# Transposing quantised weights with TensorE and VectorE in place of transposing transfers

**Profile.** One profiled execution on the slowest core, in us unless ns is written; L12 is line 12 of the kernel. 1 busy time (PEld: TensorE's weight loads), 2 busy tenths in 40 slices (PEclk: granted clock), 3 DMA queues, 4 the chain that ended last, 5 costly groups with the idle time before them and its releaser, 6 DMA issues.

```text
span 2970.9 us, 40876 instructions; the slowest of 8 cores (2942.8 to 2970.9 us)
## 1 busy us (share of the span) xinstructions
PE 2291.2 (77%) x13256; PEld 1097.3 (37%) x13256; DVE 1832.0 (62%) x1996; ACT 1449.0 (49%) x1880; POOL 79.1 (3%) x152
## 2 busy tenths in 40 slices
PE   2677777777577688888588888888897478888887
PEld 2444445455233344444242222222222134444443
DVE  4999988898265677777343333333312377777775
ACT  5566666676321333333235777777782123333322
POOL 1000000000000000000000000000001000000000
PEclk8688888888789799999799999999998789999999
DMA  6545444544549211110360000000004811111111
GB/s 136 120 111 125 129 121 107 134 104 104 171 149 107 70 43 43 43 43 29 99 200 12 16 16 12 16 12 16 15 17 153 277 56 36 43 43 43 43 36 50
DMA packets 211081, 230.12 MB, mean 77 GB/s; under 512 B 110456, under 2 KB 171256, under 8 KB 210112
## 3 DMA queue, kind: packets, MB, share of 16 engines
q1 hardware_dynamic: 196704, 172.95, 21.2%
q0 software_dynamic: 14176, 54.55, 7.7%
HBM read 171.64 MB, written 59.51 MB: 78 GB/s over the span
## 4 chain that ended last, share of the span: by engine, by line
PE 40%; DVE 28%; issue 14%; DMA 8%; ACT 5%; SPq 3%; DVEq 1%; POOLq 0%; POOL 0%; ACTq 0%
PE PS L733 11%; PE PS L773 5%; PE PS L833 4%; DVE fcol L1427 3%; PE PS L848 3%; DVE hq L1475 3%; PE PS L849 3%; DVE hid L1423 2%; PE PS L541 2%; DMA xr_scr<-b_x 2%; ACT b_p L1155 2%; PE PS L809 2%; DMA xin<-xr_scr 2%; DMA xr_scr<-xout 2%; PE PS L704 2%
## 5 line engine op out<-in xcount | busy, mean ns | idle before, releaser
L704 PE MATMUL PS<-wgate,xqT 128*128 128x512 bf16 (+1 forms) x1536 | 556.9, 370 | 64.0 <-DVE hid L1423 44.8
L1155 ACT ACTIVATE b_p<-PS 128x1024 bf16<-128x1024 f32 x512 | 511.4, 1033 | 143.7 <-PE PS L833 129.6
L705 PE MATMUL PS<-wup,xqT 128*128 128x512 bf16 (+1 forms) x1536 | 555.7, 370 | 0.0
L1088 ACT ACTIVATE silu<-PS 128x512 f32<-128x512 f32 x192 | 107.1, 559 | 539.0 <-PE PS L705 539.0
L733 PE MATMUL PS<-wdown,hqT 128*128 128x512 bf16 x1408 | 345.7, 410 | 25.0 <-ACT hqT L1098 25.0
L704 PEld LDWEIGHTS PS<-wgate,xqT 128*128 128x128 bf16 x1536 | 152.8, 100 | 234.5 <-issue 101.0
L1233 DVE SCALAR_TENSOR_TENSOR xout<-PS,xout 128x512 f32<-128x512 f32 x64 | 41.7, 689 | 299.1 <-PE PS L733 260.7
L733 PEld LDWEIGHTS PS<-wdown,hqT 128*128 128x128 bf16 x1408 | 146.9, 105 | 211.6 <-issue 73.9
L773 PE MATMUL PS<-b_xnT,b_wqk 128*128 128x512 bf16 x512 | 182.4, 390 | 52.1 <-DVE b_t L1500 51.8
L848 PE MATMUL PS<-b_p,b_v 128*65 128x512 bf16 x512 | 197.1, 385 | 33.1 <-DVE b_pv L1523 27.5
L705 PEld LDWEIGHTS PS<-wup,xqT 128*128 128x128 bf16 x1536 | 152.8, 99 | 149.0 <-issue 15.1
(11 more groups left out here) (197 smaller groups left out, 3941.2 us busy)
## 6 DMA issues: line engine op xcount, KB each, us to landing
xin<-xr_scr SPq DMA_DIRECT2D x32, 512.0 KB, 4.0
xout<-xr_scr SPq DMA_DIRECT2D x32, 512.0 KB, 3.3
b_x<-xr_scr POOLq DMA_DIRECT2D x32, 512.0 KB, 5.0
qstage<-wg SPq DMA_DIRECT2D x11, 1024.0 KB, 7.4
qstage<-wu SPq DMA_DIRECT2D x11, 1024.0 KB, 6.5
wdown<-wdT_scr SPq DMA_DIRECT2D x4, 2816.0 KB, 17.7
wgate<-wgT_scr SPq DMA_DIRECT2D x10, 1024.0 KB, 13.2
wup<-wuT_scr SPq DMA_DIRECT2D x10, 1024.0 KB, 13.9
```

What stands on the lines that cost most here:

```text
L704: pe.matmul(g, xT[:, kc * 128:(kc + 1) * 128], m.WG[:, a:a + cols], start=(kc == 0), stop=(kc == 7))
L705: i = pe.matmul(u, xT[:, kc * 128:(kc + 1) * 128], m.WU[:, a:a + cols], start=(kc == 0), stop=(kc == 7))
L1088: ac.activation(out=m.SIL[k % 2][:, 0:cols], in_=m.bankf(2 * (k % 2), cols), func=AF.Silu).then_inc(S["f_silu"], 1)
L1155: ac.activation(out=m.P[g % 4][:], in_=m.pairf(2 * (g % 2)), func=AF.Exp, scale=0.125).then_inc(S["b_exp"], 1)
```

**Old kernel.**

| what | before |
|---|---|
| time, median of 3 runs | 2994.22 us (2970.05 to 3038.17) |
| time of the profiled execution | 2972.41 us |
| its span, slowest core (1) | 2970.9 us |
| busy over the span: PE, DVE, ACT, POOL | 77%, 62%, 49%, 3% |
| DMA packets, of them under 512 B | 211081, 110456 |
| granted TensorE clock, cores 0 to 7 | 0.901 to 0.909 |

**Reference program.**

```python
def fp4_quant_dequant(x):                      # blocks of 16 along the last dim
    scale = max(max(abs(xb)) / 6, 1e-12)
    return GRID[searchsorted(MID, abs(xb / scale))] * sign(xb) * scale

def fp4_linear(x, w):                          # w is [out, in]
    return einsum('bsk,nk->bsn', fp4_quant_dequant(x), fp4_quant_dequant(w))

# attn_a, by chunk and head
A = solve_triangular(eye - A0, eye)            # unit lower triangular inverse
v = A @ v;  k_cumdecay = A @ (k_beta * decay_exp)
# then a scan over chunks:
v_new = v_i - kcd_i @ S
o_i = k_i * de @ S + attn @ v_new
S = chunk_total_decay * S + (k_i * dw).T @ v_new

x = x + attn_a(layernorm(x))
x = x + ffn(layernorm(x));  x = x + attn_b(layernorm(x));  x = x + ffn(layernorm(x))
```

**Patch.** The two transposing transfers of each quantised block are gone. TensorE transposes each half of a block with up to eight 128 x 128 transposes into PSUM bank 4 or 5, after its preparation step in rounds 1, 2, 4 and 5 of a pass, and VectorE copies the bank into the staging tile, in two places of its pass. The SP queue waits for the two copies and writes the staging tile to HBM as before. To have banks 4 and 5 free, both products of a Newton round now use banks 2 and 3. The transposed U, which had been put into banks 2 and 3, goes to banks 4 and 5 and waits for the copies.

```diff
@@ -82,7 +82,7 @@
     "a_mv", "a_nb", "a_n2", "a_cols", "a_beta", "a_kn", "a_kb", "a_kd", "a_kde", "a_vb", "a_um", "a_y0", "a_at",
     "a_res",
 
-    "q_in0", "q_in1", "q_in2", "q_t", "q_sq", "q_done", "q_tr0", "q_tr1", "q_out0", "q_out1",
+    "q_in0", "q_in1", "q_in2", "q_t", "q_sq", "q_done", "q_tr", "q_ev", "q_out0", "q_out1",
 
     "f_xin", "f_rin", "f_out", "f_w0", "f_w1", "f_w2", "f_w3", "f_w4", "f_w5", "f_wd0", "f_wd1",
     "f_gu", "f_xTpe", "f_hTpe", "f_dn",
@@ -281,19 +281,12 @@
     load(2)
     for i in range(NQ + 1):
         if i < NQ:
-            src, w, dst = tasks[i]
             sp.wait_ge(S["q_done"], i + 1)
             if i + 3 < NQ:
                 load(i + 3)
-            if i >= 2:
-                sp.wait_ge(S["q_out%d" % (i % 2)], 16 * (i // 2))
-            for two in range(2):
-                out = m.QT[i % 2][:, 0:2 * w].rearrange("p (c q) -> p c q", q=256)
-                sp.dma_start_transpose(out=out[:, :, two * 128:two * 128 + 128],
-                                       in_=m.QOUT[i % 2][:, two * w:two * w + w]).then_inc(S["q_tr%d" % (i % 2)], 16)
         if i:
             _, w, dst = tasks[i - 1]
-            sp.wait_ge(S["q_tr%d" % ((i - 1) % 2)], 32 * ((i - 1) // 2 + 1))
+            sp.wait_ge(S["q_ev"], 2 * i)
             sp.dma_start(out=dst, in_=m.QT[(i - 1) % 2][:, 0:2 * w].rearrange("p (c q) -> p c q", q=256)
                          ).then_inc(S["q_out%d" % ((i - 1) % 2)], 16)
     barrier(sp, m, 1)
@@ -562,10 +555,11 @@
         i.then_inc(S["a_atpe"], 1)
     for half in range(2):
         pe.wait_ge(S["a_um"], 2 * n + half + 1)
-        pe.wait_ge(S["wt_ac"], 17) if n == 0 else pe.wait_ge(S["a_z"], 12 * n)
-        pe.matmul(m.bankf(2 + half), m.CST["neye"][:], m.CST["eye8"][:, 0:512], start=True, stop=False)
+
+        pe.wait_ge(S["q_ev"], 4 * n + 1 + half)
+        pe.matmul(m.bankf(4 + half), m.CST["neye"][:], m.CST["eye8"][:, 0:512], start=True, stop=False)
         for h in range(4 * half, 4 * half + 4):
-            i = pe.matmul(hs(m.bankf(2 + half), h % 4), hs(m.UM, h), eye[:], start=False, stop=(h % 4 == 3))
+            i = pe.matmul(hs(m.bankf(4 + half), h % 4), hs(m.UM, h), eye[:], start=False, stop=(h % 4 == 3))
         i.then_inc(S["a_utpe"], 1)
     yield
 
@@ -641,6 +635,25 @@
     yield
 
 
+def pe_quantised(pe, m, r):
+
+    S, i, two = m.S, r // 2, r % 2
+    w = m.qtasks()[i][1]
+    pe.wait_ge(S["q_done"], i + 1)
+    if r >= 2:
+        pe.wait_ge(S["q_ev"], r - 1)
+    for c in range(w // 128):
+        a = two * w + c * 128
+        k = pe.transpose(hs(m.bankb(4 + two), c), m.QOUT[i % 2][:, a:a + 128], m.CST["eye128"][:])
+    k.then_inc(S["q_tr"], 1)
+
+
+def quantised_tiles(t, j):
+
+    i = {1: 2 * t + 1, 2: 2 * t + 1, 4: 2 * t + 2, 5: 2 * t + 2}.get(j, -1)
+    return [2 * i + (j in (2, 5))] if 0 <= i < NQ else []
+
+
 def pe_attn_a(pe, m):
 
     S, eye = m.S, m.CST["eye128"]
@@ -664,13 +677,14 @@
                         i = pe.matmul(hs(b, h % 4), hs(Y, h), hs(m.UTM, h), start=False, stop=(h % 4 == 3))
                     i.then_inc(S["a_zpe"], 1)
             next(prep, None)
+            for r in quantised_tiles(t, j):
+                pe_quantised(pe, m, r)
             if 0 <= t < NT:
                 for half in range(2):
+
                     k = 12 * t + 2 * j + half
                     pe.wait_ge(S["a_z"], k + 1)
-                    if t and j == 0:
-                        pe.wait_ge(S["a_yu"], 12 * t)
-                    b = m.bankf(4 + half)
+                    b = m.bankf(2 + half)
                     pe.matmul(b, eye[:], Y[:, half * 512:(half + 1) * 512], start=True, stop=False)
                     for h in range(4 * half, 4 * half + 4):
                         i = pe.matmul(hs(b, h % 4), hs(m.RZ, h), hs(Y, h), start=False, stop=(h % 4 == 3))
@@ -974,7 +988,7 @@
         ac.wait_ge(S["a_utpe"], 2 * n + half + 1)
         if n:
             ac.wait_ge(S["a_zpe"], 12 * n)
-        ac.copy(out=m.UTM[:, half * 512:(half + 1) * 512], in_=m.bankf(2 + half)).then_inc(S["a_ut"], 1)
+        ac.copy(out=m.UTM[:, half * 512:(half + 1) * 512], in_=m.bankf(4 + half)).then_inc(S["a_ut"], 1)
     yield
 
 
@@ -1038,7 +1052,7 @@
                 for half in range(2):
                     k = 12 * t + 2 * j + half
                     ac.wait_ge(S["a_ype"], k + 1)
-                    ac.copy(out=Y[:, half * 512:(half + 1) * 512], in_=m.bankf(4 + half)).then_inc(S["a_yu"], 1)
+                    ac.copy(out=Y[:, half * 512:(half + 1) * 512], in_=m.bankf(2 + half)).then_inc(S["a_yu"], 1)
             next(seq, None)
         for _ in prep:
             pass
@@ -1276,7 +1290,7 @@
             own.mark(v.scalar_tensor_tensor(out=src, in0=sq, scalar=QC0, in1=src, op0=ALU.add, op1=ALU.add))
             yield
             if k >= 2:
-                v.wait_ge(S["q_tr%d" % (k % 2)], 32 * (k // 2))
+                v.wait_ge(S["q_tr"], 2 * (k - 1))
             else:
 
                 v.wait_ge(S["wt_pe"], 17)
@@ -1288,6 +1302,24 @@
                                    op1=ALU.mult).then_inc(S["q_done"], 1)
             v.wait_ge(S["q_done"], k + 1)
             yield
+
+
+def quantised_out(m, r):
+
+    i, two = r // 2, r % 2
+    w = m.qtasks()[i][1]
+    out = m.QT[i % 2][:, 0:2 * w].rearrange("p (c q) -> p c q", q=256)[:, :, two * 128:two * 128 + 128]
+    return out, m.bankb(4 + two)[:, 0:w].rearrange("p (c q) -> p c q", q=128)
+
+
+def dve_quantised(v, m, r):
+
+    S, i = m.S, r // 2
+    v.wait_ge(S["q_tr"], r + 1)
+    if i >= 2:
+        v.wait_ge(S["q_out%d" % (i % 2)], 16 * (i // 2))
+    out, bank = quantised_out(m, r)
+    v.tensor_copy(out=out, in_=bank).then_inc(S["q_ev"], 1)
 
 
 def dve_statistics_a(v, m, own, n):
@@ -1369,6 +1401,9 @@
             v.wait_ge(S["a_kT"], n + 1)
             v.tensor_tensor(out=m.KDE[r][:], in0=m.KT[:], in1=m.DEALL[:], op=ALU.mult).then_inc(S["a_kde"], 1)
         q(2)
+        for j in (1, 2):
+            for k in quantised_tiles(t, j):
+                dve_quantised(v, m, k)
         if prep:
             for half in range(2):
                 v.wait_ge(S["a_vpe"], 2 * n + half + 1)
@@ -1388,6 +1423,10 @@
             if n >= 2:
                 v.wait_ge(S["a_vnpe"], 2 * (n - 1))
             v.tensor_tensor(out=m.YB[n % 2][:], in0=m.UM[:], in1=m.CST["eye8"][:], op=ALU.add).then_inc(S["a_y0"], 1)
+        for j in (4, 5):
+            for k in quantised_tiles(t, j):
+                dve_quantised(v, m, k)
+        if prep:
             for half in range(2):
                 c = slice(half * 512, (half + 1) * 512)
                 v.wait_ge(S["a_atpe"], 2 * n + half + 1)
```

**Predicted.** The prediction took VectorE to bound the first stage, with passes of about 43 us. It summed 48 us of copies + 5 - 10, about 43 us on 2994, and predicted 3036 us, within 2995 to 3080.

**After the run.** New time over old: 1.0114, so slower.

The kernel after the change took 3020.01 us (median of 4 runs, 3016.40 to 3022.26), the kernel before 2993.58 us (median of 4 runs). The ratio is 1.0114, with a 95% interval of 1.0079 to 1.0150: slower by about 34 us, or 24 to 45 us. A run of which one die was granted a lower clock is left out of all ratios, and in the profile of the run with the bank plan alone two cores were granted 0.72 and 0.73 in the stretch from 130 to 740 us, so its stage end is the mean of the other six.

A forecast was written before the change was run, and what follows sets the result against it.

The forecast's parts named there:

- 48 us of copies: On VectorE in the first stage: 68 added copies out of PSUM at 0.7 us, 48 us or 2.8 us a pass.
- a later start of the transposed U: The transposed U also waits for the last copies, behind the 0.69 us addition of the identity: some 5 us added.
- idle time that fills: Idle time in the first stage that the new work fills: some 10 us taken off the sum.
- nothing timed waits for the transposing transfers: The VectorE instruction needing a drained output buffer idled 0.4 us over 34 executions; removing the transfers is credited with nothing.
- merging the Newton banks costs nothing: Newton products in the first stage: each already waited for the copy that frees its bank, so no cost.
- a copy takes about 0.7 us: VectorE copies of up to 128 x 1024 out of PSUM, all operands bf16: about 0.7 us each.
- The slower side: Copies at the unpacked 1.23 us, 83 us of VectorE time, giving 3075 us; slower by over 2%, chance 0.28.
- little of VectorE's 26.5 us wait for the value product: Two new transpose groups precede that product on TensorE, so little of VectorE's 26.5 us wait was expected to hide copies.
- TensorE's transposes, put at about 1.0 us a group: TensorE gets four groups of eight transposes a pass, each about 1.0 us, mostly in its idle time.

**Why the prediction was right, and where it was not.**

The prediction was 3036 us in a range of 2995 to 3080, and 3020.01 us was measured, slower than before by 1.14% (0.79 to 1.50%). The sum was 48 us of copies, plus 5 for a later start of the transposed U, less 10 for idle time that fills.

The main cause of the outcome is the 68 copies out of PSUM on VectorE, the engine that the attn_a stage waits on. They added 41.8 us of work there, and the end of the stage moved by 22.5 us, from 779.9 to 802.4 us. With one transpose in place of up to eight per group on TensorE, and the waits of the change kept, full copies ended the stage at 805.5 us and copies an eighth as wide at 786.3 us (one execution each): full copies are enough for the whole growth without most of TensorE's new work, and their width is worth 19.2 us there. Doing every copy twice moved the stage to 839.6 us. TensorE's transposes are a second delay that runs beside the copies. With all of them in place, copies an eighth as wide still ended the stage at 796.0 us, only 6.4 us earlier, since VectorE then waited 34.7 us in place of 12.5 us for the value product behind them.

Point by point:

- That nothing timed waits for the transposing transfers, so that their removal brings nothing: right. With only the transfers left out of the kernel before, the stage ended at 778.3 us, and the ratio was 0.9984 (0.9947 to 1.0020).
- That merging the Newton banks costs nothing: right. The bank plan alone gave a ratio of 0.9991 (0.9955 to 1.0028).
- That a copy takes about 0.7 us, since all of its operands are bf16: right, 0.653 us on average. The slower side, copies at 1.23 us, did not come. The 68 copies still kept VectorE busy for 41.8 us and not 48, since copies in a row overlap a little (1.22 to 1.28 us a pair) and eight are narrower.
- That little of VectorE's 26.5 us wait for the value product would hide the copies, because two new groups of transposes stand ahead of that product: wrong. This is the step that failed. The wait fell to 12.5 us, so 14 us of copies went into it. In all, 41.8 us of copies moved the stage by 22.5 us, so that some 19 us were hidden and not 10; the waits on VectorE place 15 of them, and 4 stay open. The transposes do push the product back, as assumed: with all transposes and narrow copies VectorE waited 34.7 us for it. But full copies occupy VectorE for that time as well, so the two delays run side by side and are paid once.
- That TensorE's transposes, put at about 1.0 us a group, mostly fit its idle time: right in effect for this kernel (51.1 us in 68 groups), where the copies hold VectorE up for as long. With narrow copies they cost 9.7 us (786.3 to 796.0 us), with full ones the stage ended no later (805.5 with one transpose per group, 802.4 with all).
- That the transposed U, now behind the last copies, adds some 5 us: no run isolates it. TensorE waits 20.1 us for those copies, and with narrow copies and one transpose per group, where it waits 16.5 us, all that is left of the change costs 6.4 us of stage.
- Two sums of the prediction are off in themselves: its terms add up to 3037 us and not 3036, and with 83 us for slow copies to 3072 us and not 3075. Neither changes the argument.

So the mechanism and the engine were right. The forecast for the stage, 43 us against 22.5, was too high by some 20 us: about 9 from the hidden time, 6 from the copies, and the 5 us for the transposed U, which no run shows. The total came closer (34 us timed) by luck, since about 12 us of the timed difference lie in later stages that run the same instructions; no run shows that the change put them there, and with every copy done twice those stages took 2184.1 us, against 2192.5 us after the change and 2177.9 us before it.

**What to carry to other kernels.**

The transposing transfers cost nothing here, because nothing timed waited for them: without them the stage ended 1.6 us earlier, within the spread of the cores. Moving their work onto the engine that sets the pace was paid, less what that engine's own waits could take up. Look for these waits at the very place where the new work is put: in the pass that was read, a pair of copies right ahead of steps that had waited 0.93 and 1.04 us was hidden, and a pair where the next step had followed at once was paid. Taking away one of two delays that overlap can give back little: narrow copies took 31 us of work away and returned 6.4 us, so test two suspects as a square, each with and without the other.

**What was not expected of the hardware.**

TensorE got more to do and its busy time in the stage hardly grew, at a higher granted clock. From 130 to 740 us, core 0 after the change, and then the same stretch with narrow copies:

```profile
130.00:740.00 610.00, 454.22 (x4276) 313.22 (x4273) 564.39 (x578) 401.65 (x680) 35.50 (x66) 0.88 0.29 92
```

```profile
130.00:740.00 610.00, 468.94 (x4284) 317.41 (x4283) 540.65 (x579) 402.81 (x679) 35.55 (x66) 0.86 0.29 92
```

Before the change the same stretch held 3974 matmuls in 453.02 us at a granted clock of 0.85 (in shares of full speed, a mean over the stretch, between the two levels of the clock); after it 4276 in 454.22 us at 0.88. With narrow copies 4284 matmuls took 468.94 us at 0.86, 14.7 us more for the same work, and with full copies and one transpose per group the clock was 0.84 or 0.85 on all cores. More transposes alone do not bring the higher clock: with all transposes it was 0.85 or 0.86 over the cores with narrow copies, and 0.85 to 0.87 with every copy done twice. The higher clock fits that the stage ended 3.1 us earlier with all transposes than with one, but that the clock is the reason was not tried by itself.
